# Scores of the second attention: one product on 128 rows over four heads of different groups, instead of four products on 32 rows

**Profile.** One profiled execution on the slowest core, in us unless ns is written; L12 is line 12 of the kernel. 1 busy time (PEld: TensorE's weight loads), 2 busy tenths in 40 slices (PEclk: granted clock), 3 DMA queues, 4 the chain that ended last, 5 costly groups with the idle time before them and its releaser, 6 DMA issues. The chain is left out here.

```text
span 1704.0 us, 40635 instructions
## 1 busy us (share of the span) xinstructions
PE 1495.2 (88%) x11606; PEld 1267.1 (74%) x11606; DVE 1209.6 (71%) x4763; ACT 1033.1 (61%) x3315; POOL 853.2 (50%) x1333
## 2 busy tenths in 40 slices
PE   0489999999999999999677879996799999998894
PEld 0479888988888888899544457774699999895672
DVE  5589999999999999999668646664633443425665
ACT  4578888778888888878443435553444444443352
POOL 0776666666666666666305744444322233323242
PEclk9999999999999999999969989998755666658897
DMA  7494699500000000000014634443311111001345
GB/s 298 154 225 104 172 207 224 129 0 0 0 0 0 0 0 0 0 0 1 23 61 121 200 113 126 124 124 100 107 42 45 49 54 57 22 14 38 93 122 192
DMA packets 144673, 142.23 MB, mean 83 GB/s; under 512 B 65969, under 2 KB 125169, under 8 KB 143154
## 3 DMA queue, kind: packets, MB, share of 16 engines
q1 hardware_dynamic: 134290, 112.49, 25.6%
q0 software_dynamic: 10272, 28.39, 4.6%
HBM read 76.77 MB, written 77.80 MB: 91 GB/s over the span
## 5 line engine op out<-in xcount | busy, mean ns | idle before, releaser
L679 ACT ACTIVATE prob<-bS,ntop 128x128 f32<-128x128 f32 x512 | 186.7, 420 | 4.1 <-DVE ntop L485 4.0
L580 POOL TENSOR_TENSOR rs<-ve,half 128x6 f32<-128x6 f32 x128 | 177.5, 1386 | 0.0
L588 POOL TENSOR_SCALAR kv<-kv,rs,nb 128x128 f32<-128x128 f32 x256 | 150.8, 595 | 27.4 <-POOL nb L583 27.4
L663 ACT COPY pT<-bP 128x512 f32<-128x512 f32 x128 | 75.7, 591 | 143.9 <-PE bP L342 143.9
L462 DVE SCALAR_TENSOR_TENSOR qn<-qn,mv,rs 128x128 f32<-128x128 f32 x512 | 156.0, 365 | 6.5 <-POOL rs L580 5.0
L333 PE MATMUL bS<-kT,qT 128*128 128x128 f32 x1024 | 138.2, 278 | 10.8 <-ACT prob L679 10.8
L309 PE MATMUL bq<-w,xq 128*128 128x256 f16 x1024 | 133.7, 274 | 4.2 <-DVE xq L434 4.2
L650 ACT ACTIVATE qT<-bqT,vecs 128x256 f32<-128x256 f32 x256 | 134.8, 594 | 3.5 <-PE bqT L293 3.4
L333 PEld LDWEIGHTS bS<-kT,qT 128*128 128x128 f32 x1024 | 126.1, 194 | 14.0 <-issue 12.7
L2176 DVE TENSOR_REDUCE l_ntop<-l_bS 128x4 f32<-128x512 f32 x64 | 44.2, 691 | 128.2 <-PE l_bS L1989 127.8
L577 POOL TENSOR_TENSOR ve<-mv,eps 128x6 f32<-128x6 f32 x128 | 35.1, 274 | 198.3 <-DVE mv L455 198.3
(11 more groups left out here) (370 smaller groups left out, 4373.1 us busy)
## 6 DMA issues: line engine op xcount, KB each, us to landing
by_slot<-zeros SPq DMA_DIRECT2D x5, 4096.0 KB, 27.0
f_xblk<-by_slot SPq DMA_DIRECT2D x79, 132.0 KB, 2.1
by_slot<-zeros SPq DMA_DIRECT2D x1, 10112.0 KB, 35.7
l_back<-by_pick SPq DMA_DIRECT2D x16, 512.0 KB, 3.6
f_wstage<-by_expert SPq DMA_DIRECT2D x16, 480.0 KB, 3.7
l_piece<-by_expert SPq DMA_DIRECT2D x16, 352.0 KB, 3.1
f_xblk<-by_slot SPq DMA_DIRECT2D x39, 130.0 KB, 2.1
wo_stage<-in_wproj SPq DMA_DIRECT2D x8, 512.0 KB, 4.4
```

Source lines behind the costliest of these rows:

```text
L580: nc.gpsimd.tensor_tensor(rs[:, t, :], ve[:], r["half"][:, 0:6], ALU.pow).then_inc(rs_ready, 1)
L588: done = nc.gpsimd.tensor_scalar(key, key, rs[:, t, 4 + j:5 + j], nb[:, t, j:j + 1], ALU.mult, ALU.add)
L679: done = nc.scalar.activation(prob[:, t, h, :], bS[:, h, :], ACT.Exp, bias=ntop[:, t, h:h + 1], accum_out=total[:, t, h:h + 1])
```

**Starting point.**

- median of 3 runs: 1712.51 us (1709.12 to 1715.61)
- the profiled execution's own time: 1705.7 us
- its span in the profile: 1704.0 us
- TensorE busy: 1495.2 us, 88%
- VectorE busy: 1209.6 us, 71%
- ScalarE busy: 1033.1 us, 61%
- GpSimd busy: 853.2 us, 50%

**Task.**

```python
Q = (query @ Wq).reshape(b, q_len, 4, 4, 16) / math.sqrt(16)   # (batch, q, group, head in group, d)
K = (key @ Wk).reshape(b, kv_len, 4, 16)
V = (value @ Wv).reshape(b, kv_len, 4, 16)
scores = jnp.einsum('bqghd,bkgd->bghqk', Q, K)
scores = scores + m * rel                 # m: one slope per head, rel[q, k] = k - q
scores = jnp.where(mask, scores, neg)
w = jax.nn.softmax(scores, axis=-1)
out = jnp.einsum('bghqk,bkgd->bqghd', w, V).reshape(b, q_len, 256)
return out @ Wo
```

**Modification.** Before, a step c held the four heads of group c, and multiplied four query tiles of 32 rows with one key tile of the same 32 rows. After, step c holds one head of each of the four groups: one query tile on all 128 rows is multiplied with a key tile `kz` of 128 rows by four blocks of 128 columns, in which block g is zero outside the rows of group g. The order of heads in the exponentials' sums and in the weighing of V follows. `kz` is four times as large as `kx`; its position and bias rows are written by VectorE (blocks 0 and 1) and ScalarE (blocks 2 and 3), and so are the projected keys of each batch.

```diff
-        kx = m.sb("l1_kx", [P, B, S], F32)
+        kz = m.sb("l1_kz", [P, B, G1, S], F32)
...
             def project_kv(b):
                 reach(pe, s["k_ready"], b - 1)
+                reach(pe, s["k_taken"], b - 1)
...
-                rows = slice(c * HEAD_ROWS, (c + 1) * HEAD_ROWS)
-                for j in range(QPK):
-                    done = nc.tensor.matmul(bS[c % 2][:, j, :], qx[rows, u, j, :], kx[rows, b, :], start=True, stop=True)
-                done.then_inc(s["scored"], 1)
+                nc.tensor.matmul(bS[c % 2][:].rearrange("p g s -> p (g s)"), qx[:, u, c, :],
+                                 kz[:, b, :, :].rearrange("p g s -> p (g s)"), start=True, stop=True).then_inc(s["scored"], 1)
...
-                for h in range(4):
-                    at = (4 * g + h) * DH1
+                for h in range(G1):
+                    at = (QPK * h + g) * DH1
                     done = nc.tensor.matmul(bO[:, at:at + DH1], pT[:, t, h, :],
-                                            vv[:, b if c >= 0 else b - 1, g * DH1:(g + 1) * DH1], start=True, stop=True)
+                                            vv[:, b if c >= 0 else b - 1, h * DH1:(h + 1) * DH1], start=True, stop=True)
...
         @block.scalar
+            def bias_rows():
+                act.wait_ge(s["number_ready"], 1)
+                act.wait_ge(s["minus_ready"], 1)
+                for c in (2, 3):
+                    nc.scalar.activation(kz[:, :, c, :], number[:].unsqueeze(1).broadcast_to([P, B, S]), ACT.Identity,
+                                         scale=ident[:, c * HEAD_ROWS + DH1:c * HEAD_ROWS + DH1 + 1],
+                                         bias=minus[:, c:c + 1]).then_inc(s["k_rows_ready"], 1)
+            def take_k(b):
+                act.wait_ge(s["k_projected"], b + 1)
+                for c in (2, 3):
+                    rows = slice(c * HEAD_ROWS, c * HEAD_ROWS + DH1)
+                    done = nc.scalar.activation(kz[rows, b, c, :], bS[b % 2][rows, 0, :], ACT.Copy, scale=1.0 / WS)
+                done.then_inc(s["k_taken"], 1)
...
-                                                accum_out=total[:, u, 4 * c + h:4 * c + h + 1])
+                                                accum_out=total[:, u, QPK * h + c:QPK * h + c + 1])
...
             act.wait_ge(small_loaded, 16 * len(small))
+            bias_rows()
             act.wait_ge(s["pads_cleared"], 4)
...
             for n in range(B):
+                if n == 0:
+                    act.wait_ge(s["k_masked"], 16 * G1)
+                take_k(n)
                 take_v(n)
...
         @block.vector
-                nc.vector.tensor_scalar(kx[:], number[:].unsqueeze(1).broadcast_to([P, B, S]), is_row[:, 0:1], is_row[:, 3:4],
-                                        ALU.mult, ALU.add).then_inc(s["k_rows_ready"], 1)
+                dve.wait_ge(s["minus_ready"], 1)
+                for c in (0, 1):
+                    nc.vector.tensor_scalar(kz[:, :, c, :], number[:].unsqueeze(1).broadcast_to([P, B, S]),
+                                            in_head[:, first, c].unsqueeze(1), minus[:, c:c + 1], ALU.mult,
+                                            ALU.add).then_inc(s["k_rows_ready"], 1)
...
             def take_k(b):
                 dve.wait_ge(s["k_projected"], b + 1)
-                nc.vector.scalar_tensor_tensor(out=kx[:, b, :], in0=bS[b % 2][:, 0, :], scalar=1.0 / WS, in1=kx[:, b, :],
-                                               op0=ALU.mult, op1=ALU.add).then_inc(s["k_ready"], 1)
+                for c in (0, 1):
+                    rows = slice(c * HEAD_ROWS, c * HEAD_ROWS + DH1)
+                    done = nc.vector.tensor_scalar(kz[rows, b, c, :], bS[b % 2][rows, 0, :], 1.0 / WS, None, ALU.mult)
+                done.then_inc(s["k_ready"], 1)
...
-            sp.wait_ge(s["k_rows_ready"], 1)
+            sp.wait_ge(s["k_rows_ready"], G1)
             for c in range(G1):
                 at = c * HEAD_ROWS + DH1 + 2
-                sp.dma_start(kx[at:at + 1, :, :], r["maskneg"][:]).then_inc(s["k_masked"], 16)
+                sp.dma_start(kz[at:at + 1, :, c, :], r["maskneg"][:]).then_inc(s["k_masked"], 16)
```

More of the change, by code:

```diff
@@ L1865, in attention1 @@
         slopes = m.sb("l1_slopes", [P, H1, 2], F32)
-        is_row = m.sb("l1_is_row", [P, 4], F32)
+        is_one = m.sb("l1_is_one", [P, 1], F32)
+        minus = m.sb("l1_minus", [P, G1], F32)
         row_slope = m.sb("l1_row_slope", [P, 2, QPK], F32)
@@ L1898, in attention1 @@
         names = ("q_projected", "k_projected", "v_projected", "q_ready", "k_ready", "v_ready", "scored",
-                 "number_ready", "pads_cleared", "slopes_loaded", "row_step", "k_rows_ready", "k_masked", "ntop_ready", "exp_done", "p_turned", "pT_ready", "o_ready", "rtotal_ready", "on_ready", "on_turned",
+                 "number_ready", "pads_cleared", "slopes_loaded", "row_step", "k_taken", "minus_ready", "k_rows_ready", "k_masked", "ntop_ready", "exp_done", "p_turned", "pT_ready", "o_ready", "rtotal_ready", "on_ready", "on_turned",
                  "oT_ready", "y_ready", "y_added", "piece_high", "piece_scaled", "piece_low")
@@ L2058, in _ @@
             pe.wait_ge(s["k_ready"], B)
+            pe.wait_ge(s["k_taken"], B)
             pe.wait_ge(s["v_ready"], B)
@@ L2139, in bias_rows @@
                 first = DH1
[L2140 to L2144, removed]
+                nc.vector.tensor_scalar(minus[:], in_head[:, first + 1, :], -1.0, None, ALU.mult).then_inc(s["minus_ready"], 1)
+                then(nc.vector.tensor_reduce(is_one[:], in_head[:, first + 2, :], AX, ALU.add))
                 dve.wait_ge(s["slopes_loaded"], 16)
@@ L2151, in bias_rows @@
                                              spread[:].rearrange("p i j c -> p (i j) c"), AX, ALU.add))
-                then(nc.vector.tensor_scalar(row_slope[:, 0, :], row_slope[:, 0, :], is_row[:, 2:3], None, ALU.add))
+                then(nc.vector.tensor_scalar(row_slope[:, 0, :], row_slope[:, 0, :], is_one[:], None, ALU.add))
                 dve.wait_ge(s["number_ready"], 1)
-                nc.vector.tensor_scalar(kx[:], number[:].unsqueeze(1).broadcast_to([P, B, S]), is_row[:, 0:1], is_row[:, 3:4],
-                                        ALU.mult, ALU.add).then_inc(s["k_rows_ready"], 1)
+                dve.wait_ge(s["minus_ready"], 1)
[3 more added lines that the diff above has]
+                                            ALU.add).then_inc(s["k_rows_ready"], 1)
                 for j in range(QPK):
```

**After the run.** Change in run time: -6.9%.

The changed kernel takes 1594.01 us (median of 8 runs, 1591.3 to 1600.23) against 1711.56 us of the kernel before on the same chip (8 runs): a ratio of 0.9314, 95% interval 0.9296 to 0.9332.

The account below looks back on a forecast made before the run. The prediction took TensorE to bound the second attention's loop. From 1712.5 us it took 17 for fewer instructions and 44 for the clock, and added 4 ahead of the loop: 1655 us, 8 times in 10 between 1625 and 1703.

Parts of the forecast that it names:

- the clock term: Second attention's loop: a higher TensorE clock was to save 44 us, two thirds of the 67 left beside the instruction saving.
- TensorE bounds the loop: Second attention's loop, 1216 to 1525 us: TensorE nine tenths busy is the limit, so time saved there shows at the end.
- The fewer instructions save 0.25 to 0.29 us per step: Score products of the 64 loop steps: two instructions instead of eight were to save 17 us in all.
- the price of a pass: Score products of one step after the change: 4 x 446 ns = 1.78 us at the lower clock, about 0.9 higher.
- Full-height products hold the higher clock: Second attention's loop: score products on 128 rows were to hold 2.4 GHz for much of it, saving 44 us.
- A batch at 2.4 GHz would take about 14 us: Second attention's loop: a batch with its projections, 14 us against 19.4 now, at most 84 us less in all.
- 4 us more ahead of the loop: Before the second attention's loop: filling the larger key tile and four copies per batch, partly hidden, were to add 4 us.
- The way to slower: Second attention's loop: fewer, longer instructions lose its fifth at 2.4 GHz, some 50 us net, about 1755; chance of slower 0.08.

**Why the time fell further than was predicted.**

The main cause of the outcome is TensorE's clock. In the loop of the second attention it went from 0.62 to 0.98 of 2.4 GHz, and the stretch from the first score to the last from 309.6 us (1215.8 to 1525.4) to 197.8 (1224.4 to 1422.2). What raised it is the height of the score products: with the score product of the changed kernel cut into four, still on 128 rows, the clock was 0.97 and the kernel took 1598.58 us; with it left whole but on 32 rows (the other 96 left out) the clock was 0.60 and the kernel took 1715.82, no faster than the kernel before. Why rows count for the clock stays open.

How much is the clock alone can be worked out from the kernel before with eight unneeded full-height products in each step. Its loop lasted 260.8 us at a clock of 0.97, of which the unneeded products took 64 x 0.87 = 55.7. That leaves 205.1 us with the old 32-row scores: an estimate of 104.5 us for the clock, and 7.3 us for the new form of the products. Each figure is from one execution, and the executions of one kernel lie some 10 us apart, so the 7.3 is not shown by this alone. The passes point the same way: to the start of what follows, one takes 0.86 to 0.94 us after the change, and 1.08 before it at the same clock of 1.00, which in 64 steps makes an estimated 9 to 14 us.

The step that failed is the size of the clock term. The prediction put the clock at 44 us, two thirds of the 67 that it held possible for it; the estimate above gives 104.5.

Point by point:

- *TensorE bounds the loop, so time saved there is saved at the end.* Right. It was busy 306.47 of 310 us, and the shorter loop shows in full: the loop is 111.8 us shorter and what follows it 6.8, the loop starts 8.6 later, and the profiled span is 110.0 us shorter. After the change it is busy 184.88 of 200 us; between 1240 and 1420 us it waits 13.7 us for VectorE's normalised rows.
- *The fewer instructions save 0.25 to 0.29 us per step, 17 us in all.* Wrong. At the lower clock a score pass of two instructions on 32 rows took 2.07 us, the same as eight. The weight loads between the small products cost next to nothing: at 128 rows, going from one product back to four moved the median by 4.6 us, within overlapping intervals. What failed was the price of a pass, four times 446 ns, from the output product on 256 columns, taken for the lower clock and halved for the higher. But 446 is a mean over both clocks; at the higher one the same product measured 271 ns, and four of them, 1.08 us, are what the pass of eight took there.
- *Full-height products hold the higher clock for two thirds of what the clock can give, 44 us of 67.* The mechanism was right and the size was the main miss. They hold it nearly throughout (0.98), and the terms for instructions and clock together came to 111.8 us in the loop where 61 were put down.
- *A batch at 2.4 GHz would take about 14 us, 84 us less in all.* Too long: 197.8 / 16 = 12.4. The only price that the prediction had for the projections of q, 2.55 us, came from a stretch at the lower clock (0.50 from 1375.0 to 1378.2 us); at 2.4 GHz they take 1.50. That is 1.1 of the 1.6 us; where the rest lay can't be told, as the 14 us were not itemised.
- *4 us more ahead of the loop.* Near: TensorE starts the key projections 1.9 us later after the last FFN product, and they take 4.2 us longer, 6.1 us in all. Of the 4.2, TensorE's wait for VectorE's copies of the keys is 2.9 (4.0 us instead of 1.1). The loop starts 8.6 us later; the other 2.5 lie in stages that the change does not touch.
- Not forecast: behind the loop the products of the last steps also run at the higher clock. In the 34.6 us behind the last score the granted clock is 0.85 instead of 0.70, and from the last score's start to the end of the span takes 171.8 us instead of 178.6.
- *The way to slower, that longer instructions lose the clock,* did not happen in the kernel; with 32 rows the longer instruction left it where it was.

The range failed because the ceiling itself was too low: with all of the 84 us the sum would have come to 1712.5 - 84 + 4 = 1632.5 us, still 38.5 above the measured time. The trace of the kernel before allowed a better one, as an estimate: with TensorE busy throughout at a mean granted clock of 0.62, the stretch of 310 us would take 310 x 0.62 = 192 us at 1.00. The loop after takes 197.8.

The Trainium skill, "TensorE: Matmul & The Clock Gate", section "Part 1: The HAM clock gate", says that the default state of the clock is throttled and that activity releases it, with two levels, half and full. This case's rows agree on the levels: 0.50 from 1240 to 1250 us before the change, 1.00 from 1240 to 1260 after it, and mixtures elsewhere. But the profile's busy time did not tell the level here: before the change TensorE showed 306.47 us busy of 310 and had 0.62. The page's section "Why this matters for your kernels" counts a product on 32 rows as costing the same time as one on 128. At one clock the single instruction agrees (587 ns at the shortest on 32 rows, 592 on 128), while a pass of two to the start of what follows took 1.05 us on 32 rows and 0.86 to 0.94 on 128; over the loop it was 318.0 us on 32 rows against 197.8.

**What to carry to other kernels.**

Where TensorE is busy throughout at a low granted clock, look at the height of its products before their number: multiplying zeros on all 128 rows can be much cheaper than multiplying only what is needed on 32. Estimate the ceiling of such a change from the stretch's length times its mean granted clock, which came within 6 us here, rather than from a sum of rows whose clock is mixed. Full-height products that nothing needs are a quick test: if the kernel gets faster with them, the clock is what it lacks.

**What the runs showed of the hardware.**

- Eight unneeded products on 128 rows per step, 0.87 us of a step's TensorE time, made the kernel before 3.6% faster (1654.85 us against 1711.25).
- With half as many, the clock was 1.00 for 120 us, fell behind a wait of 0.78 us, and then averaged 0.70, between 0.50 and 1.00 in stretches of 10 us; one run took 1668.77 us and another 1718.96. What makes it fall there, and why it does not stay up again, was not tested.
- In the changed kernel's loop the clock fell twice, each time behind a wait of 3.2 us for the normalised rows, and came back soon: it was 0.57 from 1346 to 1350 us and 1.00 from 1350 to 1360. Behind a wait of 0.50 us (1256.4 us) it stayed at 1.00. In the kernel before, it was down behind a wait of 0.40 us (1384.8 us) and stood at 0.50 from 1387 to 1399, with TensorE busy all that time.
- At the same clock of 1.00, a score pass to the start of the transposes took 1.08 us on 32 rows (eight instructions), 1.05 on 32 rows (two), 0.89 to 0.98 on 128 rows (eight) and 0.86 to 0.94 on 128 rows (two). Height, not only the clock, made it shorter; the reason stays open.
